# Two unsplit first chunks, a bank of its own for the turned x1, and groups between the second and third step

### What does this kernel compute?

```python
x = x_emb                                   # 512 x 39 x 16
for W in (W0, W1):                          # 128 x 1521, 128 x 4992
    last = x.shape[1]
    inter = (x[:, :, None, :] * x_emb[:, None, :, :]).reshape(B, last * F, D)
    x = jnp.einsum('bid,hi->bhd', inter, W)
    outs.append(x.sum(axis=-1))
return jnp.concatenate(outs, axis=-1)
```

### What does the change do?

- Chunks 0 and 1 (`WHOLE = 2`) are multiplied unsplit in all steps. Their squares come by a load of their own and one squaring on ScalarE, into a tile with zeroed other rows, with no split and no placing.
- The turned x1 gets a PSUM bank of its own; the second half of the output accumulator moves into the first bank of x1. A(c) now waits for the copy of x1 of chunk c-2, and the turn for the low part of the turn before.
- TensorE's order becomes A(c), turn of c-1, B(c), the groups of c-2, C(c), squares(c). In chunk 1 the squares of chunk 0 and the turn stand around C(1).
- ScalarE rounds A's tiles ahead of all four group copies; VectorE forms the low squares earlier in its order.
- The loads of `xg_in` go from SyncE's queue to GpSimd's; block fills of chunk c are issued at place c of SyncE's order, where they were at place c+1. Squares are placed one chunk ahead, not two.
- w0 is laid out in three contiguous parts, the squares' weights apart and unsummed; x of chunk 1 comes in two loads.

```diff
+WHOLE = 2
...
-PIECES = CHUNKS // 4
+PIECES = -(-(CHUNKS - WHOLE) // 4)
...
-        turned = x1_acc
+        turned = ps("turned", [P, CW])
         p_acc = [ps(f"p_acc{g}", [P, CW])[:, 0:GW] for g in range(GROUPS)]
-        out_acc = [ps(f"out_acc{h}", [P, CW])[:, 0:HALF] for h in range(2)]
+        out_acc = [ps("out_acc0", [P, CW])[:, 0:HALF], x1_acc[0][:, 0:HALF]]
...
+            def load_halves(c):
+                sp.dma_start(x_in[:, x_cols(c, 0, 3)], chunk_of_x(c)[:, 0:3 * CW]).then_inc(first_loaded[c], 16)
+                if c == 0:
+                    load_w0(0)
+                sp.dma_start(x_in[:, x_cols(c, 3, 2)], chunk_of_x(c)[:, 3 * CW:XW]).then_inc(x_loaded[c], 16)
...
+            load_halves(0)
             load_w0(1)
+            sp.wait_ge(squares_zero, 1)
+            sp.dma_start(sq_first[0:SQ, :, :], x_first[:, :].rearrange("p (c n) -> p c n", n=CW))\
+                .then_inc(first_squares_loaded, 16)
             load_w0(2)
-            load_x(1)
-            load_xg(0)
-            load_xg(1)
+            load_halves(1)
+            load_x(2)
             sp.dma_start(ident[:, :], identity[:, :]).then_inc(ident_loaded, 16)
-            load_x(2)
             for c in range(CHUNKS):
                 if c + XS < CHUNKS:
                     load_x(c + XS)
-                if c >= 1:
-                    fill_blocks(c - 1)
-                    if c + 1 < CHUNKS:
-                        load_xg(c + 1)
+                fill_blocks(c)
                 if c in (3, 5, 7):
                     load_w1((c - 3) // 2)
-            fill_blocks(CHUNKS - 1)
...
             def place_squares(c):
-                k = c % 2
-                if c % 4 == 0:
-                    pool.wait_ge(sq_high_done, c // 4 + 1)
-                    pool.wait_ge(sq_low_done, c // 4 + 1)
-                if c >= 2:
+                k, (piece, part_of) = c % 2, divmod(c - WHOLE, 4)
+                if part_of == 0:
+                    pool.wait_ge(sq_high_done, piece + 1)
+                    pool.wait_ge(sq_low_done, piece + 1)
+                if c >= WHOLE + 2:
                     pool.wait_ge(step_done[3], c - 1)
-                rows = slice(c % 4 * SQ, (c % 4 + 1) * SQ)
+                rows = slice(part_of * SQ, (part_of + 1) * SQ)
                 for n, part in enumerate((sq_high, sq_high, sq_low)):
                     pool.dma_start(s_tile[n * SQ:(n + 1) * SQ, k, :].bitcast(F32), part[rows, :].bitcast(F32))\
                         .then_inc(s_loaded[k], 16)
+            def load_xg(c):
+                if c >= 2:
+                    pool.wait_ge(xg_low_done, c - 1)
+                pool.dma_start(xg_in[:, c % 2], x_groups[:, c * GROUPS:(c + 1) * GROUPS, :])\
+                    .then_inc(xg_loaded[c % 2], 16)
...
+            pool.memset(sq_first[:, :, :], 0.0).then_inc(squares_zero, 1)
+            pool.memset(blocks[:, :, :, :, :].bitcast(F32), 0.0).then_inc(blocks_zero, 1)
+            pool.wait_ge(w0_loaded[2], 16)
+            load_xg(0)
+            pool.dma_start(ones8[:, :], owner[:, :]).then_inc(ones_loaded, 16)
             load_squares(0)
-            pool.dma_start(ones8[:, :], owner[:, :]).then_inc(ones_loaded, 16)
-            pool.memset(blocks[:, :, :, :, :].bitcast(F32), 0.0).then_inc(blocks_zero, 1)
-            place_squares(0)
-            load_squares(1)
-            place_squares(1)
+            load_xg(1)
             for c in range(CHUNKS):
                 split_xg(c)
                 if c + 2 < CHUNKS:
-                    place_squares(c + 2)
-                if c % 4 == 3 and c // 4 + 2 < PIECES:
-                    load_squares(c // 4 + 2)
+                    load_xg(c + 2)
+                if WHOLE <= c + 1 < CHUNKS:
+                    place_squares(c + 1)
+                if c % 4 == 1 and c // 4 + 1 < PIECES:
+                    load_squares(c // 4 + 1)
...
+            def first_squares():
+                act.wait_ge(first_squares_loaded, 16)
+                act.activation(sq_first[:, :, :], sq_first[:, :, :], ACT.Square).then_inc(first_squares_done, 1)
...
                 split_xg(c)
                 if c == 2:
                     act.wait_ge(weights_low, W0_LOW)
+                if WHOLE <= c + 1 < CHUNKS:
+                    high(c + 1, 0)
+                elif c + 1 == CHUNKS:
+                    late_w1_to_high(0)
                 if c >= 2:
                     p_to_sbuf(c - 2, 0)
                     p_to_sbuf(c - 2, 1)
-                if c + 1 < CHUNKS:
-                    high(c + 1, 0)
-                else:
-                    late_w1_to_high(0)
-                if c >= 2:
                     p_to_sbuf(c - 2, 2)
                     p_to_sbuf(c - 2, 3)
                 if c >= 1:
                     turned_to_high(c - 1)
-                if c + 1 < CHUNKS:
+                if WHOLE <= c + 1 < CHUNKS:
                     high(c + 1, 1)
-                else:
+                elif c + 1 == CHUNKS:
                     late_w1_to_high(1)
                     late_w1_to_high(2)
-                if c % 4 == 2 and c // 4 + 1 < PIECES:
-                    square(c // 4 + 1)
+                if c % 4 == 0 and 0 < c and c // 4 < PIECES:
+                    square(c // 4)
...
             dve.memset(x1[:, :], 0.0).then_inc(zeros_ready, 1)
-            product(0, 0)
-            sum_w0(0)
-            product(0, 1)
-            sum_w0(1)
-            product(0, 2)
-            sum_w0(2)
-            sum_w0(3)
+            dve.memset(s_tile[SQ_PARTS * SQ:P, :, :].bitcast(F32), 0.0).then_inc(places_zero, 1)
+            for n in range(3):
+                product(0, n)
+                sum_w0(n)
+            product(1, 0)
+            split_w0(0)
+            product(1, 1)
+            product(1, 2)
+            split_w0(1)
+            split_w0(2)
             low_squares(0)
-            for part in range(3):
-                split_w0(part)
-            for c in range(CHUNKS):
+            for c in range(1, CHUNKS):
                 if c + 1 < CHUNKS:
                     product(c + 1, 0)
                     product(c + 1, 2)
+                    if c % 4 == 1 and 1 < c:
+                        low_squares(c // 4)
                     low(c + 1, 0)
                     product(c + 1, 1)
                 else:
                     late_w1_to_low(0)
-                if c >= 1:
-                    turned_to_low(c - 1)
+                turned_to_low(c - 1)
                 if c + 1 < CHUNKS:
                     low(c + 1, 1)
-                if c % 4 == 2 and c // 4 + 1 < PIECES:
-                    low_squares(c // 4 + 1)
...
             def pairs(c, s):
                 acc = x1_acc[c % 2][:, :]
                 if s == 0 and c >= 2:
-                    pe.wait_ge(turned_low, c - 1)
+                    pe.wait_ge(x1_out, c - 1)
                 tiles = (2 * s, 2 * s + 1)
-                if c == 0 or s == 2:
-
+                if c < WHOLE or s == 2:
                     pe.wait_ge(product_done[s], c + 1)
                     if c == 0:
                         pe.wait_ge(w0_summed, s + 1)
                     for n, t in enumerate(tiles):
                         weights, moving = ((w0_whole[:, n, :], z_whole[:, c % 2, n, :]) if s == 2 else
-                                           (w0_in[:, 0, t, :], z[:, t, :]))
+                                           (w0_in[s][:, 0, n, :], z[:, t, :]))
                         mm = pe.matmul(acc, weights, moving, start=(t == 0), stop=False)
...
             def squares(c):
-                k, rows = c % 2, slice(0, SQ_PARTS * SQ)
-                pe.wait_ge(s_loaded[k], 16 * SQ_PARTS * (c // 2 + 1))
+                k = c % 2
                 if c == 0:
+                    pe.wait_ge(first_squares_done, 1)
+                if c < WHOLE:
+                    weights, moving = w0_squares, sq_first[:, c, :]
+                else:
+                    pe.wait_ge(s_loaded[k], 16 * SQ_PARTS * ((c - WHOLE) // 2 + 1))
+                    weights, moving = w0_high[:, FULL, :], s_tile[:, k, :]
+                if c == WHOLE:
                     pe.wait_ge(weights_low, W0_LOW)
-                pe.matmul(x1_acc[k][:, :], w0_high[rows, FULL, :], s_tile[rows, k, :], start=False, stop=True)\
-                    .then_inc(step_done[3], 1)
+                    pe.wait_ge(places_zero, 1)
+                pe.matmul(x1_acc[k][:, :], weights, moving, start=False, stop=True).then_inc(step_done[3], 1)
             def turn_x1(c):
                 if c == 0:
                     pe.wait_ge(ident_loaded, 16)
+                else:
+                    pe.wait_ge(turned_low, c)
                 pe.wait_ge(x1_out, c + 1)
                 for g in range(GROUPS):
                     at = slice(g * P, (g + 1) * P)
-                    mm = pe.transpose(turned[c % 2][:, at], x1[:, at], ident[:, :])
+                    mm = pe.transpose(turned[:, at], x1[:, at], ident[:, :])
                 mm.then_inc(x1_turned, 1)
...
```

(110 more changed lines are left out.)

### What did one profiled run look like?

How to read it: one execution, slowest core, us unless ns; L and a number is a source line. 1 busy time by engine, 2 the same in 40 slices (tenths; PEclk the granted TensorE clock), 3 DMA queues, 4 the chain that set the end, 5 groups by cost and what they waited for, 6 DMA issues and landing times.

```text
span 177.2 us, 2234 instructions
## 1 busy us (share of the span) xinstructions
PE 154.2 (87%) x746; PEld 116.0 (65%) x746; DVE 133.0 (75%) x121; ACT 100.8 (57%) x172; POOL 43.7 (25%) x74
## 2 busy tenths in 40 slices
PE   6477088899895999699969999899999999999994
PEld 3032064858572875568556958668586799998993
DVE  1279739889898589598877989898896687499400
ACT  2134213778463756667636677567565996798000
POOL 7506441404503140047220404506211000000000
PEclk9969759999999999999999999999999999999999
DMA  5999996889699997879995878683232110100000
GB/s 181 279 413 421 333 321 97 258 169 331 170 380 293 254 327 215 311 167 338 266 320 98 304 153 284 191 226 76 55 73 30 24 19 0 58 5 0 30 4 30
DMA packets 26908, 33.23 MB, mean 188 GB/s; under 512 B 19984, under 2 KB 23184, under 8 KB 24976
## 3 DMA queue, kind: packets, MB, share of 16 engines
q1 hardware_dynamic: 25008, 28.88, 54.8%
q0 software_dynamic: 1888, 4.20, 8.6%
HBM read 26.84 MB, written 0.52 MB: 154 GB/s over the span
## 4 chain that ended last, share of the span: by engine, by line
DVE 41%; PE 32%; DMA 13%; ACT 6%; issue 4%; POOL 1%; SPq 1%; DVEq 0%; ACTq 0%; POOLq 0%
DVE z L456 17%; DVE z_low L461 14%; DMA s_tile<-sq_low 8%; DVE z_whole L456 8%; ACT z_high L340 5%; DMA x_in<-x_rows 5%; PE out_acc L602 4%; PE out_acc L613 4%; PE out_acc L614 4%; PE out_acc L612 4%; PE x_acc L562 3%; PE x_acc L564 2%; PE x_acc L563 2%; PE x_acc L556 2%; PE p_acc L593 2%
## 5 line engine op out<-in xcount | busy, mean ns | idle before, releaser
L340 ACT ACTIVATE z_high<-z 128x1024 fp32r<-128x1024 f32 x30 | 31.8, 1059 | 30.3 <-DVE z L456 30.2
L456 DVE TENSOR_TENSOR z<-x_in 128x1024 f32<-128x1024 f32 x32 | 41.5, 1296 | 8.6 <-DMA x_in<-x_rows 4.5
L461 DVE TENSOR_TENSOR z_low<-z,z_high 128x1024 fp32r<-128x1024 f32 x30 | 37.8, 1261 | 12.0 <-ACT z_high L340 12.0
L295 POOL DMA_DIRECT2D s_tile<-sq_high x32 | 16.0, 504 | 79.0 <-PE x_acc L572 45.2
L357 ACT ACTIVATE p<-p_acc 128x320 f32<-128x320 f32 x64 | 25.8, 434 | 10.1 <-PE p_acc L595 10.0
L562 PE MATMUL x_acc<-z_high,w_high 128*128 128x512 f32 x60 | 26.9, 449 | 5.0 <-DVE x1t_low L471 4.8
L556 PE MATMUL x_acc<-z_whole,w_whole 128*128 128x512 f32 x64 | 30.0, 592 | 0.0
L593 PE MATMUL p_acc<-blocks,x1t_high 128*128 128x320 f32 x64 | 20.1, 313 | 4.9 <-issue 4.9
L564 PE MATMUL x_acc<-z_high,w_low 128*128 128x512 f32 x60 | 24.1, 402 | 0.0
L563 PE MATMUL x_acc<-z_low,w_high 128*128 128x512 f32 x60 | 24.1, 402 | 0.0
L562 PEld LDWEIGHTS x_acc<-z_high,w_high 128*128 128x128 f32 x60 | 11.6, 194 | 15.1 <-DVE x1t_low L471 13.8
(11 more groups left out here) (43 smaller groups left out, 219.4 us busy)
## 6 DMA issues: line engine op xcount, KB each, us to landing
x_in<-x_rows SPq DMA_DIRECT2D x15, 1280.0 KB, 8.6
blocks<-xg SPq DMA_DIRECT2D x128, 19.5 KB, 4.6
w_in<-w SPq DMA_DIRECT2D x3, 832.0 KB, 4.8
s_tile<-sq_high POOLq DMA_DIRECT2D x32, 64.0 KB, 6.0
xg_in<-x_groups SPq DMA_DIRECT2D x16, 78.0 KB, 3.5
x_sq<-x_squares POOLq DMA_DIRECT2D x4, 256.0 KB, 7.8
s_tile<-sq_low POOLq DMA_DIRECT2D x16, 64.0 KB, 6.6
x_in<-x_rows SPq DMA_DIRECT2D x1, 768.0 KB, 4.3
```

Of the source, the lines that this page charges most:

```text
L340: act.activation(z_high[:, tiles, :], z[:, tiles, :], ACT.Copy).then_inc(high_done[s], 1)
L456: dve.tensor_tensor(to, second, first, ALU.mult).then_inc(product_done[s], 1)
L461: dve.tensor_tensor(z_low[:, tiles, :], z[:, tiles, :], z_high[:, tiles, :].bitcast(F32), ALU.subtract).then_inc(low_done[s], 1)
```

### How long did it take before?

| what | value |
|---|---|
| median of 2 runs | 177.66 us (177.19 to 178.13) |
| the profiled execution, its own time | 178.96 us |
| its span | 177.2 us |
| busy: PE, PEld, DVE, ACT, POOL | 154.2, 116.0, 133.0, 100.8, 43.7 us |
| one low part of the turned x1 (DVE L471) | 0.68 us |
| one z_high copy (ACT L340, mean) | 1.059 us |
| granted TensorE clock, 20 to 30 us | 0.67 |
| granted TensorE clock, 30 to 145 us | 1.00 |

### What was expected?

VectorE's work per split chunk, with a remaining wait, was taken as the floor of a steady period, about 7.4 us; the final layer, TensorE's, stays. 177.7 - 5.5 (start) - 4.2 (periods) = 168.0, stated as 168.5 us, range 164.5 to 173.5.

### Faster or slower?

Faster: a run takes 2.9% less time than it did.

| what | before | changed |
|---|---|---|
| median, all timed executions | 178.03 us (23; 176.21 to 180.68) | 177.57 us (24; 171.66 to 182.31) |
| ratio, changed to before | | 0.9714 (95% interval 0.9668 to 0.976) |
| profiled execution, its time and span | 178.96, 177.2 us | 182.31, 180.5 us |

The ratio counts only executions near the fastest of each kernel, which leaves out most of the changed kernel's; over all of them the two medians are level, and the changed kernel's spread is 10.7 us against 4.5. The profiled execution of the changed kernel is the longest of its 24, so the waits read from it are long ones.

The account below looks back on a forecast made before the run.

Parts of the forecast that it names:

- Direction: Whole kernel: chances 0.88 faster by over 2%, 0.09 within 2%, 0.03 slower.
- The start: Before chunk 3's first product: it moves from 33.38 to near 28 us, 5.5 us gained net of chunk 1's slower matmuls.
- The steady period: 12 periods between 33.38 and 128.77 us: 7.6 us each instead of 7.95, 4.2 us gained.
- The squares' pieces still stall ScalarE three times: Steady part: these stalls stay, one reason to forecast 7.6 us a period and not the floor of about 7.4.
- the floor of 7.4: Steady period: VectorE's 7.1 us per split chunk plus an estimated 0.3 us left of the wait on ScalarE's rounding copy.
- The DMA share of 0.87: DMA engines already stand at 0.87 of the span, the other reason not to forecast the floor.
- The waits for the blocks: Steady part, TensorE's groups: three waits of 4.9 us in sum should go, with block fills issued earlier.
- the two thirds of a period: Steady part: the extra time the groups get before they need their blocks.
- The way to the other side: Turn after first pairs: ScalarE misses x1's copy by 0.9 us a chunk, 12.6 us, about 181 us; chance of slower 0.03.

### Why was the prediction right in its direction and its start, and where it was too good?

**Direction.** A gain of over 2% was forecast; the ratio is 0.9714 (0.9668 to 0.976), near 172.9 us from 178.03 and inside the stated range of 164.5 to 173.5. The likeliest time named, 168.5 us, was not reached by any execution (the shortest on record, one beyond the 24 of the table, took 170.99 us), and the median of all 24, 177.57 us, lies above the range. By the ratio a little over half of the forecast gain came; the rest was there to be had and was given back.

**Main cause of the outcome.** The change brings the first split chunks forward, but it also moves the placing of the squares. The split squares of four chunks lie in one buffer, and ScalarE may square the next four only when DMAs on GpSimd's queue have placed the last of the old ones. The change puts this placing behind the split and load of xg of the very chunk in which ScalarE comes to the next square. The last placement is then issued only 2.5 to 3.8 us before ScalarE is ready, where the kernel before issued it 6.6 to 7.7 us ahead. ScalarE, which works in order, stands at the square with the copy of x1 behind it. In the profiled execution of the changed kernel, the longest of 24, it stood there 9.0 us (before 1.5), and TensorE waited 13.7 us ahead of the turn of x1, 12.0 of them right behind the three squares. With two sets of split squares, which take this wait away, the ratio fell from 0.9714 to 0.9446, worth 4.8 us of 178 (medians: 167.71 us of four executions, 177.57 of the changed kernel's 24). With the placing moved ahead of xg alone the ratio was 0.949 (168.35 us).

**The start.** The forecast put the first product of chunk 3 near 28 us, from 33.38, a gain of 5.5 us, because the squares' placement (6.80 us) leaves the path. It came at 28.43, and at 26.54 with two sets of squares; chunk 2's, put at about 19 us, came at 20.89 and 19.00. This term was right, a little small. No run undid the second unsplit chunk alone, so how the start's gain divides among the parts of the change is not shown.

**The steady period.** The forecast was 7.6 us a period where the kernel before took 7.95, 4.2 us gained over 12 periods. The kernel as changed took 8.66 in the profiled execution; with two sets of squares it took 7.58, and the 11.3 us between the span of that kernel and that of the kernel before are the start (6.8) and the periods (4.5). The step that was mis-sized is the one said of the squares: "The squares' pieces still stall ScalarE three times". For it, and for busy DMA engines, only the 0.2 us between the floor of 7.4 and 7.6 were left, 2.4 us in all. What it held was 4.8 us in all by the ratios, and 1.1 us a period, 13 us in all, in the long profiled execution. The floor itself was read well: with two sets, 11 of the 12 periods took 7.43 us in the mean. The first took 9.18, and in it the granted clock of TensorE stood at 0.50 from its start until after 31 us. So the nearness of 7.58 to 7.6 is in part luck, as 7.6 was to hold stalls that this kernel doesn't have. The DMA share of 0.87 that the forecast gave for the span is that of the stretch from 80 to 100 us; over the span the shares of the queues on the profile's page add up to 0.64.

**Why its price was wrong.** The price of a wait is the time to landing less the head start of the issue. The transfer of the last part took 8.08 us before and 8.22 us after, at the middle one of the three squares. What moved was its head start, 6.7 us before and 2.5 us after. The same sum holds at the other two squares of the changed kernel, where transfers of 4.48 and 6.17 us with a head start of 3.8 gave waits of 0.8 and 2.4 us. The diff shows it: `place_squares(c + 2)` right after `split_xg(c)` became `load_xg(c + 2)` and then `place_squares(c + 1)`. So the last placement now stands behind the split of the same pass in which ScalarE squares. Late fills of the blocks took a further 1.15 us at this square. With the placing first, the head starts were 6.5 to 7.9 us and ScalarE waited 0.6 us in all.

**The waits for the blocks.** The forecast was that TensorE's three waits of 4.9 us at the groups vanish. They did in the profile of the changed kernel. But with the old order of TensorE put back and two sets of squares the time was 167.00 us against 167.71, the same within the intervals. So the groups' place behind the second step was not needed for the gain, as far as these runs tell. It gave them less than the two thirds of a period that were forecast: with two sets of squares the groups began 3.6 us after the first step of their chunk (93.11 to 96.69), in the kernel before 1.5 us after it (104.47 to 105.97), so 2.1 us more, a little over a quarter of a period. Another wait of about the same size, which the forecast does not name, went too. In the kernel before, the first step waited ten times for VectorE to read the turned x1 out of the bank that the sum needs:

```profile
PE x_acc L562 <- DVE x1t_low L471: 4.8, 10, 1.4
```

The bank of its own for the turned x1 takes this wait away, in either order of TensorE. No run undid the bank alone, so its share of the 4.5 us that the periods gained is not shown.

**The way to the other side.** The rival was that the turn, close behind the copy of x1, is missed by 0.9 us in each chunk, 12.6 us in sum. TensorE did wait 13.7 us there, but in 6 waits, the longest 6.7 us, and not in each chunk; that the two sums are so near is chance. With TensorE's old order alone the ratio was no better (0.9842, 174.61 us), and with the squares freed the wait was 3.6 us. The place was right, the mechanism was not: what held ScalarE was the square, and not the closeness of the turn.

### What carries over to other kernels?

When a DMA frees a buffer for an engine that works in order, ask for the head start of its issue over the wait, in both versions: what stands ahead of the issue on its queue, and what that waits for. A transfer of some 8 us cost a wait of 1.5 us with 6.7 us of head start and one of 5.8 with 2.5, and all that stands behind the wait on that engine pays too. If two kernels of one design differ much in spread, a wait on a transfer can be the reason; here the spread was 10.7 us over 24 executions with the wait and 1.7 us over four without it, which is a hint and no proof.

### What was not expected of the hardware?

A stall cost more than its own length. After the wait of 6.7 us ahead of the turn, TensorE's granted clock was 0.50 between 89 and 93 us, its lower level, 1.2 GHz: a matmul of the same line took 0.43 us at 89.23 and 0.23 us at 97.16, and the step and groups that follow the stall ran at about half speed until 93.9 us. The Trainium skill ("TensorE: Matmul & The Clock Gate", Part 1: The HAM clock gate) says that an idle array falls to 1.2 GHz and that activity lifts it to 2.4 GHz; the trace agrees, with 0.50 after the wait and 1.00 from 93.9 us on. The granted clock of the changed kernel by stretch (start:end, length, busy PE, PEld, DVE, ACT, POOL, clock, DMA share, GB/s):

```profile
60.00:80.00 20.00, 19.25 (x88) 14.02 (x88) 17.96 (x17) 13.69 (x25) 7.21 (x14) 1.00 0.94 278
80.00:100.00 20.00, 13.26 (x54) 10.51 (x53) 10.63 (x11) 8.11 (x15) 5.39 (x11) 0.74 0.67 196
100.00:120.00 20.00, 19.11 (x87) 13.85 (x86) 18.43 (x18) 12.91 (x25) 6.17 (x11) 1.00 0.83 253
120.00:133.00 13.00, 10.39 (x40) 8.43 (x41) 7.65 (x8) 6.80 (x13) 3.81 (x8) 0.74 0.21 41
```

Both stretches at 0.74 hold a stall at a square. After the longest wait the turn took 1.09 us, six matmuls of the step 0.43 each and eight of the groups 0.27 each. Where the granted clock was 1.00, the same took 0.44, 0.23 and 0.15 us, so about 2.8 us were lost beside the 6.7 waited. And a small transfer within SBUF, the last of three of 64 KB, took 8.22 us to land, in a stretch in which the DMA engines were busy throughout. Over the whole kernel the median to landing was 2.6 us for the first two of such three and 6.0 us for the last. The stretch (its DMA share is the 1.05 near the end):

```profile
78.00:86.30 8.30, 3.40 (x12) 1.78 (x10) 5.54 (x6) 2.08 (x4) 0.50 (x1) 0.84 1.05 322
```
